# Second quantising of a gated expert block split into halves, with the engines' orders of work laid anew

### What is the reference?

```python
def _smooth_quant_linear(x, w):
    amax_x = jnp.max(jnp.abs(x), axis=0)
    amax_w = jnp.max(jnp.abs(w), axis=0)
    s = jnp.sqrt(jnp.maximum(amax_x, EPS) / jnp.maximum(amax_w, EPS))
    s = jnp.maximum(s, EPS)
    xs = x / s
    ws = w * s
    x_scale = jnp.maximum(jnp.max(jnp.abs(xs), axis=-1, keepdims=True), EPS) / QMAX
    w_scale = jnp.maximum(jnp.max(jnp.abs(ws), axis=-1, keepdims=True), EPS) / QMAX
    x_q = jnp.clip(jnp.round(xs / x_scale), -QMAX, QMAX)
    w_q = jnp.clip(jnp.round(ws / w_scale), -QMAX, QMAX)
    return x_q @ w_q.T * x_scale * w_scale.T

def _expert_forward(xe, guw, dw):
    h = _smooth_quant_linear(xe, guw)            # first quantising
    gate, up = jnp.split(h, 2, axis=-1)
    a = jax.nn.silu(gate) * up
    return _smooth_quant_linear(a, dw)           # second quantising; dw: the down weights
...
x = x + jnp.tanh(g_xattn[0]) * _L0_xattn_ref(_layernorm(x, axis=-1), fside_BxS2xS2_0, ctx_1024)
x = x + jnp.tanh(g_ffn[0]) * _L0_ffn_ref(_layernorm(x, axis=-1), L0_ffn_w_gate, L0_ffn_w1, L0_ffn_w2)
```

### Which lines change?

The signals `quant2`, `t5_ready` and `moved2` become two each, one for the activations and one for the down weights. `quantise2`, `turn5` and `move2` are cut into halves that can stand apart in the lists; in most blocks the down weights are quantised first, so that `round2` can start on them. The lists of all engines are laid in a new order: among other things `gelu_table`, a one-column Gelu, stands behind the first Gelus instead of ahead of them, both `split_high` halves of expert 1 stand ahead of the first `gelu`, half of expert 0's second product moves behind `hidden(3, 0)`, and `last_out_high` stands ahead of `last_out_low`. The reordered first third of the lists of VectorE and GpSimd is left out here; there, the four `mean_eps` go further down, and pieces of the first quantising change places.

```diff
@@ -210,7 +210,8 @@
         ratio2_ready, scale2_ready = sem("ratio2_ready"), sem("scale2_ready")
         scaled2, t4_ready, q2s_ready, recip2_ready = sem("scaled2"), sem("t4_ready"), sem("q2s_ready"), sem("recip2_ready")
         scales_out_ready = sem("scales_out_ready")
-        quant2, rounded2, t5_ready, moved2 = sem("quant2"), sem("rounded2"), sem("t5_ready"), sem("moved2")
+        quant2, rounded2 = [sem("quant2a"), sem("quant2w")], sem("rounded2")
+        t5_ready, moved2 = [sem("t5a_ready"), sem("t5w_ready")], [sem("moved2a"), sem("moved2w")]
         o_ready, x1_ready, row_x_ready = sem("o_ready"), sem("x1_ready"), sem("row_x_ready")
         square2_ready, pieces_ready = sem("square2_ready"), sem("pieces_ready")
         norm2_ready, norm2_dve_ready = sem("norm2_ready"), sem("norm2_dve_ready")
@@ -398,7 +399,7 @@
 
             def round2(b):
 
-                pool.wait_ge(quant2, b + 1)
+                pool.wait_ge(quant2[1], b + 1)
                 for k in range(K):
                     last = nc.gpsimd.tensor_scalar(wd2[:, b, k], qf2[:, b, J + k], -ROUND, q2s[:, b, J + k:J + k + 1],
                                                    ALU.add, ALU.mult)
...
@@ -456,17 +457,17 @@
             act_product(2)
             root2(1)
             root2(2)
-            row_part(0)
-            row_part(1)
             act_product(3)
             round2(0)
             root2(3)
             round2(1)
             scales_out(0)
             scales_out(1)
+            row_part(0)
+            scales_out(2)
+            row_part(1)
             row_part(2)
             row_part(3)
-            scales_out(2)
             round2(2)
             scales_out(3)
             round2(3)
@@ -477,8 +478,8 @@
             norm2(1, 0)
             norm2(1, 1)
             rstd2(2)
+            rstd2(3)
             norm2(2, 0)
-            rstd2(3)
             norm2(3, 0)
             scale_pieces()
 
@@ -559,19 +560,23 @@
                 nc.scalar.activation(aw[:, b, 1], dw[:, b], ACT.Identity,
                                      scale=sc3[:, b, 1:2]).then_inc(scaled2, 1)
 
-            def quantise2(b):
+            def quantise2(b, a):
 
                 act.wait_ge(recip2_ready, b + 1)
-                for c in range(2 * J):
+                for c in range(a * J, (a + 1) * J):
                     last = nc.scalar.activation(qf2[:, b, c], bk[b][:, 0, c * I:(c + 1) * I], ACT.Identity,
                                                 scale=q2r[:, b, c:c + 1], bias=ROUND)
-                last.then_inc(quant2, 1)
-
-            def move2(b):
-
-                act.wait_ge(t5_ready, b + 1)
-                nc.scalar.activation(aT2[:, b], bk[b][:, 0, 0:T], ACT.Identity, bias=-ROUND)
-                nc.scalar.activation(wT2[:, b], bk[b][:, 1, 0:D + L], ACT.Copy).then_inc(moved2, 1)
+                last.then_inc(quant2[a], 1)
+
+            def move2_a(b):
+
+                act.wait_ge(t5_ready[0], b + 1)
+                nc.scalar.activation(aT2[:, b], bk[b][:, 0, 0:T], ACT.Identity, bias=-ROUND).then_inc(moved2[0], 1)
+
+            def move2_w(b):
+
+                act.wait_ge(t5_ready[1], b + 1)
+                nc.scalar.activation(wT2[:, b], bk[b][:, 1, 0:D + L], ACT.Copy).then_inc(moved2[1], 1)
 
             def square2(b):
 
@@ -633,63 +638,71 @@
             scale1(1, 1)
             scale1(2, 1)
             quantise1(0, 1)
+            quantise1(0, 0)
             scale1(2, 0)
-            quantise1(0, 0)
             quantise1(1, 0)
+            move_row1(0)
             quantise1(1, 1)
-            move_row1(0)
             move1(0)
             scale1(3, 1)
             scale1(3, 0)
+            quantise1(2, 0)
             quantise1(2, 1)
-            quantise1(2, 0)
+            silu(0)
+            move1(1)
+            quantise1(3, 1)
+            move1(2)
             move_row1(1)
-            silu(0)
-            quantise1(3, 1)
-            move1(1)
-            move1(2)
             quantise1(3, 0)
             move_row1(2)
             silu(1)
             silu(2)
             scale2(0)
+            tanh_gates()
             move1(3)
             move_row1(3)
             scale2(1)
             silu(3)
-            quantise2(0)
+            quantise2(0, 1)
             scale2(2)
-            tanh_gates()
-            quantise2(1)
+            quantise2(0, 0)
+            quantise2(1, 1)
+            quantise2(1, 0)
             scale2(3)
-            move2(0)
-            move2(1)
-            quantise2(2)
-            quantise2(3)
+            move2_a(0)
+            move2_w(0)
+            move2_w(1)
+            move2_a(1)
+            quantise2(2, 0)
+            quantise2(2, 1)
+            quantise2(3, 1)
+            quantise2(3, 0)
             square2(0)
-            move2(2)
+            move2_a(2)
+            move2_a(3)
+            move2_w(2)
+            move2_w(3)
             square2(1)
-            move2(3)
-            split_high(0, 0)
             square2(2)
             square2(3)
-            gelu_table()
+            split_high(0, 0)
+            split_high(0, 1)
             first_turned()
-            split_high(0, 1)
+            split_high(1, 0)
+            split_high(1, 1)
             gelu(0, 0)
             hidden_high(0, 0)
             gelu(0, 1)
             hidden_high(0, 1)
             turned(1)
             half_logits()
-            split_high(1, 0)
             turned(2)
-            split_high(1, 1)
             gelu(1, 0)
+            turned(3)
             hidden_high(1, 0)
             gelu(1, 1)
             hidden_high(1, 1)
-            turned(3)
+            gelu_table()
             for e in range(2, E):
                 split_high(e, 0)
                 split_high(e, 1)
...
@@ -1180,51 +1193,51 @@
             token(0)
             token(1)
             loc_(0)
+            hot0_(0)
             hotc_(0)
-            loc_(1)
-            hot0_(0)
             hot0_(1)
             add_x(2)
             lmax_(2)
             add_x(3)
+            loc_(1)
+            lmax_(3)
             prio_(2)
-            lmax_(3)
+            prio_(3)
             pmax_(2)
-            prio_(3)
+            pmax_(3)
             onehot_(2)
-            pmax_(3)
             onehot_(3)
+            token(2)
             norm2(2, 1)
             hot0_(2)
+            norm2(3, 1)
             hot0_(3)
-            norm2(3, 1)
+            loc_(2)
+            token(3)
             loc_(3)
-            loc_(2)
-            token(2)
-            token(3)
             hotc_(1)
             hotc_(2)
             hotc_(3)
             first_turned()
             gather_index()
+            ovr()
+            split_low(0, 1, 0, 2)
             scatter_index()
             split_low(0, 0)
-            ovr()
-            split_low(0, 1, 0, 2)
             hidden_low(0, 0)
             split_low(0, 1, 2, 2)
             slot_scales()
+            expert_in(1)
             hidden_low(0, 1)
-            expert_in(1)
             relative_logits()
             expert_in(2)
+            expert_in(3)
+            split_low(1, 0)
             softmax()
-            expert_in(3)
+            slot_gates_out()
             hidden_low(1, 0)
-            split_low(1, 0)
+            hidden_low(1, 1)
             split_low(1, 1)
-            slot_gates_out()
-            hidden_low(1, 1)
             expert_add(0)
             for e in range(2, E):
                 if e > 2:
@@ -1326,11 +1339,16 @@
                                                   ident[:])
                 ins.then_inc(t4_ready, 1)
 
-            def turn5(b):
-
-                pe.wait_ge(quant2, b + 1)
-                for j in range(J):
-                    nc.tensor.transpose(bk[b][:, 0, j * P:(j + 1) * P], qf2[:, b, j], ident[:])
+            def turn5_a(b):
+
+                pe.wait_ge(quant2[1], b + 1)
+                pe.wait_ge(quant2[0], b + 1)
+                for j in range(J):
+                    ins = nc.tensor.transpose(bk[b][:, 0, j * P:(j + 1) * P], qf2[:, b, j], ident[:])
+                ins.then_inc(t5_ready[0], 1)
+
+            def turn5_w(b):
+
                 pe.wait_ge(rounded2, b + 1)
                 pe.wait_ge(row1_moved, b + 1)
                 for k in range(K):
@@ -1338,11 +1356,12 @@
                 for k in range(K):
                     ins = nc.tensor.matmul(bk[b][:, 1, D:D + L], wd2[:, b, k], wgc[:, k], start=(k == 0),
                                            stop=(k == K - 1))
-                ins.then_inc(t5_ready, 1)
+                ins.then_inc(t5_ready[1], 1)
 
             def product2(b):
 
-                pe.wait_ge(moved2, b + 1)
+                pe.wait_ge(moved2[0], b + 1)
+                pe.wait_ge(moved2[1], b + 1)
                 for j in range(J):
                     ins = nc.tensor.matmul(bk[b][:, j, 0:D + L], aT2[:, b, j * P:(j + 1) * P],
                                            wT2[:, b], start=True, stop=True)
@@ -1469,54 +1488,59 @@
```

(111 more changed lines are left out.)

### What does the profiler show before the change?

One profiled execution on the slowest core, in us unless ns is written; L12 is line 12 of the kernel. 1 busy time (PEld: TensorE's weight loads), 2 busy tenths in 40 slices (PEclk: granted clock), 3 DMA queues, 4 the chain that ended last, 5 costly groups with the idle time before them and its releaser, 6 DMA issues.

```text
span 106.4 us, 2184 instructions
## 1 busy us (share of the span) xinstructions
PE 94.4 (89%) x729; PEld 80.2 (75%) x729; DVE 83.6 (79%) x244; ACT 71.7 (67%) x158; POOL 58.5 (55%) x102
## 2 busy tenths in 40 slices
PE   0996879998787999999999999999999999999940
PEld 0334457977645977889879998999989999899930
DVE  1499999999894799999668499999959659397510
ACT  5003999999899899935635919997839658395000
POOL 6063679898988589968777401461705206051141
PEclk9999999999999999999999999999999999999998
DMA  1889498969991683410387899999999801001011
GB/s 8 282 261 368 149 366 302 338 202 399 324 331 38 184 306 108 165 35 6 99 292 293 252 346 389 366 361 332 329 421 356 294 7 42 8 0 55 0 49 49
DMA packets 14602, 22.66 MB, mean 213 GB/s; under 512 B 1287, under 2 KB 13063, under 8 KB 13568
## 3 DMA queue, kind: packets, MB, share of 16 engines
q1 hardware_dynamic: 13824, 20.46, 56.1%
q0 software_dynamic: 768, 2.07, 5.4%
HBM read 20.46 MB, written 2.10 MB: 212 GB/s over the span
## 4 chain that ended last, share of the span: by engine, by line
PE 52%; DVE 31%; issue 4%; POOL 4%; DMA 3%; POOLq 1%; ACT 1%; DVEq 0%
PE bk L1430 27%; PE bk L1441 13%; PE bk L1443 6%; DVE am L806 4%; DMA x<-in_x 3%; DVE x L887 3%; DVE st L730 3%; DVE am L753 2%; DVE am L759 2%; PE bk L1377 2%; POOL sc L382 2%; PE bk L1414 2%; DVE am L866 1%; POOLq L39 1%; DVE prio L902 1%
## 5 line engine op out<-in xcount | busy, mean ns | idle before, releaser
L499 POOL DMA_INDIRECT out<-xrow,sidx x8 | 13.4, 1676 | 30.7 <-DVE xrow L1053 23.0
L1430 PE MATMUL bk<-rows_w,w_sb 128*128 128x128 f32 x192 | 23.1, 276 | 0.1
L1430 PEld LDWEIGHTS bk<-rows_w,w_sb 128*128 128x128 f32 x192 | 22.2, 192 | 0.4 <-DVE rows_w L993 0.2
L1441 PE MATMUL bk<-w2p,hh 128*128 128x512 f32 x56 | 20.8, 410 | 0.3
L1443 PE MATMUL bk<-w2p,hl 128*128 128x256 f32 x56 | 15.7, 281 | 0.0
L591 ACT ACTIVATE w2p<-w_sb 128x1024 fp32r<-128x1024 f32 x12 | 12.3, 1053 | 5.0 <-PE bk L1443 5.0
L1041 DVE TENSOR_TENSOR hl<-bk,hh 128x512 fp32r<-128x512 f32 x16 | 10.8, 687 | 5.4 <-ACT hh L612 5.4
L1032 DVE TENSOR_TENSOR w2p<-w_sb,w2p 128x1024 fp32r<-128x1024 f32 (+1 forms) x13 | 14.4, 1136 | 0.3
L1441 PEld LDWEIGHTS bk<-w2p,hh 128*128 128x128 f32 x56 | 10.6, 188 | 2.8 <-issue 0.6
L605 ACT ACTIVATE bk<-bk 128x512 f32<-128x512 f32 x16 | 9.4, 586 | 3.6 <-PE bk L1430 3.6
L1248 PE MATMUL bk<-identb,upper 128*128 128x512 bf16 x29 | 9.1, 456 | 2.7 <-POOL upper L312 2.7
(11 more groups left out here) (177 smaller groups left out, 225.3 us busy)
## 6 DMA issues: line engine op xcount, KB each, us to landing
w_sb<-in_w SPq DMA_DIRECT2D x12, 1024.0 KB, 6.8
x<-in_x SPq DMA_DIRECT2D x4, 256.0 KB, 4.1
cw<-in_ctx_gu SPq DMA_DIRECT2D x4, 256.0 KB, 4.9
cw<-in_w SPq DMA_DIRECT2D x1, 1024.0 KB, 5.5
out<-x SPq DMA_DIRECT2D x4, 256.0 KB, 2.5
x<-in_w SPq DMA_DIRECT2D x1, 1024.0 KB, 5.6
wide_a<-in_w SPq DMA_DIRECT2D x1, 1024.0 KB, 5.2
wide_b<-in_w SPq DMA_DIRECT2D x1, 1024.0 KB, 8.3
```

The source lines that it names most:

```text
L499: nc.gpsimd.indirect_dma_start(out_rows, bass.IndirectOffsetOnAxis(ap=sidx[:, e:e + 1], axis=0), yo[:, e % 2, :], None, bounds_check=last_ ...
L1430: ins = nc.tensor.matmul(HB[e % 2][:, m, n * C:(n + 1) * C], wv[:, k, f:f + P], xgT[:, e % B, k], start=(k == 0), stop=(k == K - 1))
L1441: nc.tensor.matmul(YB[e % 2], hh[:, e % 2, n], w2p[:, e % 2, n].rearrange("p a d -> p (a d)"), start=(n == 0), stop=False)
```

### What were the times without the change?

| | before |
|---|---|
| time, median of 3 runs | 108.38 us (108.36 to 108.96) |
| profiled execution, its own time | 108.19 us |
| its span | 106.4 us |
| PE (TensorE matmul) busy | 94.4 us, 89% |
| DVE (VectorE) busy | 83.6 us, 79% |
| ACT (ScalarE) busy | 71.7 us, 67% |
| POOL (GpSimd) busy | 58.5 us, 55% |
| chain that ended last, by engine | PE 52%, DVE 31%, issue 4%, POOL 4%, DMA 3% |

### What was predicted before the run?

No one engine bounds the kernel until hidden(0, 0) near 48 us, then TensorE does almost without a gap. The sum -0.6 + 1.2 + 0.5 = +1.1 us gives 109.5 us, between 107.4 and 110.6.

### Faster or slower?

The kernel now needs 0.87% more time.

| | before | after |
|---|---|---|
| time, median of four executions | 108.38 us (108.36 to 108.96) | 109.34 us (109.27 to 109.6) |
| ratio, 95% interval | | 1.0087 (1.005 to 1.0125) |
| profiled execution, its span | 108.19 us, 106.4 us | 109.27 us, 107.5 us |

The change made the kernel 0.96 us slower. The page of the changed kernel: span, busy time by engine, the chain by engine, and two groups (line, engine, operation, count, busy us and mean ns of one, idle us before and its releaser).

A forecast was written before the change was run, and what follows sets the result against it.

The forecast's parts named there:

- 0.6 us gained ahead of the experts: Before hidden(0, 0): 0.3 us from turn4(2) going ahead of turn5, and 0.3 us from mean_eps leaving the early chain.
- 1.2 us lost to a table load ahead of the first Gelu: Start of the experts: gelu_table behind the Gelus puts its 1.28 us load before the first gelu; TensorE waits about 1.2 us more.
- 0.5 us lost at the end: Kernel end: with the low product last, both additions of 0.48 us follow it, where the first lay under TensorE's products.
- slower by over 1%: Whole kernel: the outcome given the highest chance, 0.45, against 0.33 for within 1% and 0.22 for faster by over 1%.
- little slack for TensorE behind the moved half of expert 0's product: Among the experts: the moved half of expert 0's second product leaves TensorE full, with little slack; no size given.
- the 0.3 us for the `mean_eps` calls: Ahead of the experts: the mean_eps calls leave the early chain, a gain of 0.3 us.
- The other 0.3 us: Second quantising: turn4(2) ahead of turn5 runs about 1 us earlier, of which 0.3 us was left as gain.
- the queue on VectorE that the prediction named: Ahead of the experts: last additions and choices of blocks 2 and 3 queue on VectorE, absorbing most of the 1 us.
- the two calls that the prediction named: Ahead of the last sorting masks: VectorE gets two more calls, not named individually; no separate size given.
- the place of `turn4(2)`: Second quantising: turn4(2) now stands ahead of turn5 instead of behind turn5(0), about 1 us earlier, 0.3 us counted.

### Why was the prediction near in size, and which of its steps missed?

The prediction said 109.5 us: 0.6 us gained ahead of the experts, 1.2 us lost to a table load ahead of the first Gelu, 0.5 us lost at the end. The changed kernel took 109.34 us against 108.38, which is 0.87% more and so just short of the outcome that it held likeliest, slower by over 1%.

That the sum came so near is in part luck. In the profiled spans (106.4 and 107.5 us) the gain ahead of the experts was 0.27 us, 0.33 less than predicted; the stretch with the table load lost 1.05 us, 0.15 less than predicted; and 0.16 us was gained among the experts, for which the prediction had nothing. These misses cancel. No run shows which of the moved calls gives the 0.16 us.

**The main cause.** TensorE stood still for 1.17 us ahead of the first product of the experts, because ScalarE did the first Gelu at 50.77, after both splits of expert 1 (to 49.45) and a table load of 1.28 us (49.47 to 50.75). From the start of `hidden(0, 0)`, TensorE's first step of the experts, to this product it took 5.19 us, before 4.14. Behind this stall lies a second one of similar size, which it hid. With the table load alone put back ahead of the sorting, TensorE waited 1.57 us for `softmax`, VectorE's computation of the gates, which the change had put behind the wait for the gathered rows of expert 3, and the kernel took 109.78 us. With the table load and `softmax` both put back it took 108.2 us, no slower than before the change (ratio 0.9991, 0.9964 to 1.0017). So the loss goes with the new orders of ScalarE and VectorE at the start of the experts; 1.0087 less 0.9991 is 0.96%, 1.04 us. The 0.48 us lost at the end is still in that kernel, and is made up by 0.27 us ahead of the experts and 0.21 us among them: both spans are 106.4 us. `softmax` put back without the table load was not run.

**The size of the loss was right, its cause only half.** The prediction blamed the place of `gelu_table` alone and took the load to fall just ahead of the first Gelu. It did, but only because both splits of expert 1 now stand ahead of it, which the prediction left out. With the splits of expert 1 put back instead and the load left late, the load ran at 47.83, under `hidden(0, 0)`, ScalarE still waited 0.86 us for TensorE, and the first product came 4.14 us after the start of `hidden(0, 0)`. With the load put back and the splits left early it was 4.14 us as well. The two moves make this stall only together: the splits fill the time in which the load would have been free. The page "ScalarE: Activation LUTs" of the Trainium skill (section "What ACT_TABLE_LOAD costs") gives 1283 ns for the load, which the trace bears out with 1.28 us, and adds a drain of about 1380 ns to each switch. Here no such time shows: the split ahead ended at 49.45, the load began at 49.47, and the Gelu followed 0.02 us behind the load's end.

**The second stall was missed.** The prediction noted little slack for TensorE behind the moved half of expert 0's product, but not that `softmax` had gone behind `expert_in(3)`. `expert_in(3)` is the call that takes the gathered rows of expert 3. In the changed kernel the last step of `softmax` ended 0.29 us ahead of its use (60.99 against 61.28), so a sum of the visible waits came out for this kernel and would have been wrong for its repair.

**The end was right.** Two additions of 0.48 us follow the last matmul; the end of the kernel, from the first product of the last expert on, grew by 0.48 us. With the low product of the last expert first again this stretch took 7.28 instead of 7.69 us, and the kernel 108.97 us, some 0.4 us less than the whole change.

**The gain ahead of the experts was half of the 0.6 us: 0.27 us.** The half of it that missed is the 0.3 us for the `mean_eps` calls, which leave VectorE's early chain. None of it shows at the second quantising: the first reduction of the second quantising, `amax4(0)`, started at 29.16 before and at 29.31 after the change, although VectorE's first work of the execution began at 4.20 before and at 3.91 after. The lists ahead of it changed in other ways too, and what these calls are worth alone was not run. The row before, then the row after:

```profile
29.16 0.69 DVE L866 TENSOR_REDUCE am<-bk 128x4 f32<-128x512 f32 x1
...
29.31 0.69 DVE L879 TENSOR_REDUCE am<-bk 128x4 f32<-128x512 f32 x1
```

The other 0.3 us was left over from about 1 us by which block 2 would be turned earlier. About that much came, but most of the rest was lost at another place than the queue on VectorE that the prediction named. Turning block 2 ahead of the other turns brought `amax4(2)` forward by 1.21 us (34.11 to 32.90). Block 3 did not follow: its turn still stands behind those of blocks 0 and 1 in TensorE's list, its input came no earlier from ScalarE (34.50, before 34.44), and `amax4(3)`, with all additions behind it, came only 0.27 us earlier (35.84 to 35.57). Later calls brought the additions of blocks 2 and 3 to 0.5 us (the last pair from 42.59 to 42.08), and the last sorting gave half of it back (45.37 to 45.13): it waited 0.35 us for GpSimd's `norm2(2, 0)`, which now follows `rstd2(3)`, as the prediction had it. VectorE's mask for this sorting, behind the two calls that the prediction named, was done only 0.1 us ahead of it (44.93 against 45.04), so GpSimd's order alone costs about that much. The timeline of the changed kernel, GpSimd's last two `rstd2` and two `norm2`, then TensorE's last sorting:

```profile
43.79 0.83 POOL L411 TENSOR_TENSOR x<-ve,mhalf 128x2 f32<-128x2 f32 x1 [0.16 <-ACT wide_a L585]
...
44.48 1.21 POOL L416 TENSOR_SCALAR rows_w<-x 128x256 f32<-128x256 f32 x2
...
45.13 2.12 PE L1396 MATMUL bk<-wide_b,rows_w 128*128 128x128 f32 x16 [0.35 <-POOL rows_w L416]
```

The 0.27 us is one execution against one; `hidden(0, 0)` started between 47.51 and 47.91 in the six profiled executions with the order of the change ahead of the experts, and at 47.93 in the one of before.

**What the halves are worth.** The prediction gave the gain to the place of `turn4(2)` and counted nothing for the halves. They are needed for it: with the two stalls removed, joining the halves again made the kernel 0.5% slower (108.86 against 108.2 us; ratios 1.0041 and 0.9991). `hidden(0, 0)` then started at 48.36, against 47.66 with the halves and 47.93 before the change, so without them the new order brought nothing ahead of the experts. The timeline shows a reason: `scale2(2)`, which feeds `turn4(2)`, can no longer stand between the halves on ScalarE and starts at 31.98 instead of 31.25. That this is the whole of the 0.5% was not tested; 0.23 us of the delay was there in that execution before, at the turn of block 1.

### What carries over to other kernels?

When a list of calls is laid anew, look for calls that wait for nothing and for calls whose wait varies. The table load was free only in a hole of its engine, and a call behind the gather was as late as the gather. Removing the stall that a profile shows may only show the next one, so check the slack of the waits that did not bind before a gain is promised. When a step is cut in halves, look not only at how much earlier its follower can start but also at what the same engine can do between the halves; here that fits what the halves gave.

### What did the runs show of the hardware?

A table load did not wait for what its Gelu waits for. With the splits put back it ran from 47.83 to 49.11, and the Gelu behind it started at 49.97, after 0.86 us of waiting for TensorE.

The time at which a gather of 128 rows could be used varied by some 2.4 us and more between the profiled executions, beside a 1 MB weight load that goes out when the rows of expert 1 have landed. With the table load alone put back the load went out at 50.97, ahead of the gather at 51.24, and VectorE had the rows at 57.49. With the table load and the low product of the last expert put back the load went out at 53.01, 1.3 us after the gather at 51.69, and VectorE took the rows by 55.07 at the latest. Which of the two goes out first does not decide it alone: with the splits of expert 1 put back the load went out at 51.84, 0.20 us after the gather at 51.64, and VectorE had the rows only at 57.70; in the changed kernel itself the load went out at 51.22, 0.18 us ahead of the gather, and the rows came at 56.38. That the load holds the gather up was not isolated. The executions with the table load alone put back fell into two groups, 109.02 to 109.06 and 109.74 to 109.94 us. That the gather makes these two groups fits the traces, but only an execution of the slower group was profiled.
